# Decoder layer on eight cores: the first residual sum made from the turned x by float32 transposes into PSUM

**Profiler page.** The page is one execution under the profiler, slowest core; times in us unless marked ns, Lnnn a source line. Parts: engine busy times, 40 slices in busy tenths (PEclk is TensorE's granted clock), DMA queues, the critical chain, the costliest instruction groups (busy, mean ns, idle before and its releaser), DMA issues.

```text
span 130.0 us, 2973 instructions; the slowest of 8 cores (129.3 to 130.0 us)
## 1 busy us (share of the span) xinstructions
PE 122.1 (94%) x1115; PEld 82.4 (63%) x1115; DVE 94.7 (73%) x227; ACT 77.5 (60%) x165; POOL 37.2 (29%) x45
## 2 busy tenths in 40 slices
PE   5989999999999899989999999999999999999960
PEld 2356688878898897246666445564456776864830
DVE  6277758994995649999999999999897351422771
ACT  3110995937822422368676969687878698972410
POOL 2003379456868730300005000002500134001431
PEclk9999999999999999999999999999999999999998
DMA  2999999200046930438002100000000000000022
GB/s 63 161 324 347 287 330 316 83 0 0 3 129 149 242 90 0 127 88 195 9 1 71 37 1 0 21 6 0 3 1 8 1 5 0 0 5 0 0 81 80
DMA packets 6327, 10.60 MB, mean 82 GB/s; under 512 B 906, under 2 KB 3242, under 8 KB 6314
## 3 DMA queue, kind: packets, MB, share of 16 engines
q1 hardware_dynamic: 6090, 9.90, 26.7%
q0 software_dynamic: 224, 0.52, 1.4%
HBM read 6.68 MB, written 0.52 MB: 55 GB/s over the span
## 4 chain that ended last, share of the span: by engine, by line
PE 79%; DVE 10%; DMA 4%; issue 2%; POOL 2%; POOLq 0%; ACT 0%; SPq 0%
PE ps_exp L513 23%; PE ps_work L513 19%; PE ps_av L513 13%; PE ps_wide L513 10%; PE ps_max L513 7%; DMA qw<-a_wk 4%; DVE mx L1140 4%; PE ps_work L516 3%; PE ps_exp L516 1%; DVE st L1084 1%; PE ps_max L516 1%; POOL rs L1285 1%; DVE x L1102 1%; DVE big L1205 1%; PE ps_work L701 1%
## 5 line engine op out<-in xcount | busy, mean ns | idle before, releaser
L952 ACT ACTIVATE probs<-ps_exp 128x512 f32<-128x512 f32 x64 | 35.8, 594 | 8.7 <-PE ps_exp L513 8.0
L1140 DVE TENSOR_REDUCE mx<-ps_wide 128x1 f32<-128x512 f32 x43 | 28.2, 682 | 0.8 <-PE ps_wide L513 0.4
L513 PE MATMUL ps_exp<-QS,KS 98*128 98x128 bf16 (+1 forms) x192 | 23.5, 238 | 0.0
L513 PEld LDWEIGHTS ps_exp<-QS,KS 98*128 98x128 bf16 x192 | 13.4, 97 | 10.4 <-issue 3.8
L513 PE MATMUL ps_av<-probs,vX 128*17 128x128 f32 (+1 forms) x384 | 18.8, 311 | 0.0
L513 PE MATMUL ps_wide<-KS,QS 96*128 96x512 bf16 x51 | 17.1, 381 | 0.1
L1140 DVE TENSOR_REDUCE mx<-ps_max 128x1 f32<-128x512 f32 x21 | 14.4, 683 | 0.6 <-PE ps_max L513 0.4
L513 PEld LDWEIGHTS ps_av<-probs,vX 128*17 128x17 f32 x384 | 8.4, 96 | 6.9 <-issue 4.4
L1285 POOL TENSOR_TENSOR rs<-var,minus_half 128x1 f32<-128x1 f32 (+1 forms) x6 | 3.7, 609 | 31.3 <-DVE var L1091 31.3
L1295 POOL DMA_DIRECT2D QS<-q_part x6 | 3.4, 567 | 20.7 <-ACT q_part L835 20.7
L513 PE MATMUL ps_max<-KS,QS 96*128 96x512 bf16 x25 | 8.9, 381 | 0.0
(11 more groups left out here) (209 smaller groups left out, 258.3 us busy)
## 6 DMA issues: line engine op xcount, KB each, us to landing
KS<-k_part SPq DMA_DIRECT2D x6, 256.0 KB, 3.9
k_part<-x_turned SPq DMA_DIRECT2D x2, 256.0 KB, 5.2
qw<-a_wk SPq DMA_DIRECT2D x2, 256.0 KB, 6.2
probs<-a_wv SPq DMA_DIRECT2D x1, 512.0 KB, 8.3
qw<-a_wq SPq DMA_DIRECT2D x1, 512.0 KB, 9.2
probs<-v_twice SPq DMA_DIRECT2D x1, 512.0 KB, 10.4
v_b_raw<-v_b SPq DMA_DIRECT2D x1, 512.0 KB, 10.7
x_s<-x SPq DMA_DIRECT2D x1, 512.0 KB, 12.0
```

Of the source, the lines that this page charges most:

```text
L513: return nc.tensor.matmul(dst, lhsT, rhs, start=start, stop=stop, **kw)
L952: nc.scalar.activation(probs[:, k % 8, :], psum.tile(name)[:], ACT.Exp).then_inc(psum.frees(name), 1)
L1140: nc.vector.tensor_reduce(mx[:, u, m:m + 1], psum.tile(name)[:, 0:N], axis=AX.X, op=ALU.max)\
```

**Timings so far.**

| | us |
|---|---|
| median of 3 executions | 132.81 (132.41 to 133.12) |
| span of the profiled execution, slowest core (first to last instruction) | 130.0 |
| spans of its 8 cores | 129.3 to 130.0 |
| PE busy | 122.1 (94%) |
| DVE busy | 94.7 (73%) |
| ACT busy | 77.5 (60%) |
| POOL busy | 37.2 (29%) |
| DMA moved | 10.60 MB |

**Computes.**

```python
q, k, v = x @ Wq, x @ Wk, x @ Wv
q = softmax(q, over the 64 dimensions of a head) * SCALE
k = softmax(k, over the 512 tokens)
context = einsum('bhdn,bhen->bhde', k, v)
out = einsum('bhde,bhdn->bhen', context, q)
x = layernorm(x + out @ Wo + bo)          # the first residual sum
x = layernorm(x + cross_attention(x, ctx)) # 16 heads of 16, float32 softmax
x = layernorm(x + ffn(x))                  # low-rank, gelu between
```

**Patch.**

`x` is loaded once, turned. POOL adds bo to the turned copy, in which it is one number per partition, in two halves, each after DVE has taken the low part from it. The step `o t` opens its bank with two float32 transposes of 128 x 128 in place of the identity product of 256 columns. The turned x gets a buffer of its own in place of the one it shared with `k_part`, `x1b` lies in `x1`, and the row of bo is no longer loaded 128 times over: 640 KB less in all.

```diff
-    load_wv, load_wvc, load_wq, load_v1, load_x, load_wkc, ones, load_c, ...
+    load_wv, load_wvc, load_wq, load_v1, load_rows, load_wkc, ones, load_c, ...
...
-        row_s = sb("row_s", [P, 3, D])
-        bo_a, bo_c, b2_s = (row_s[:, i, :] for i in range(3))
+        row_s = sb("row_s", [P, 2, D])
+        bo_c, b2_s = (row_s[:, i, :] for i in range(2))
+        bo_a = sb("bo_a", [P, C])
...
-        x_s = sb("x_s", [P, T, D])
+        x_raw = sb("x_raw", [P, C, N])
...
-        x_raw = k_part[:].rearrange("p k c n -> p (k c n)").bitcast(F32)[:, 0:C * N]...
-        x1b = x_s
+        x1b = x1
...
-            def load_x():
-                load(x_s[:], x_v, x_loaded)
+            def load_rows():
+                load(bo_a[:], a_bo_turned, bo_loaded)
                 load(row_s[:], rows, rows_loaded)
...
             def o(t):
...
                 pe.wait_ge(*psum.read(("qT", t)))
-                pe.wait_ge(resid_ready, 1)
-                mm(ps[:, 0:D], ident[:], x1[:, t, :], True, False)
+                if t == 0:
+                    pe.wait_ge(resid_ready, C)
+                for c in range(C):
+                    mm(ps[:, tile(c)], x_raw[:, c, tile(t)], ident[:], c == 0, False, is_transpose=True)
...
             def residual():
-                pool.wait_ge(x_loaded, 16)
-                pool.wait_ge(rows_loaded, 16)
-                add_row(x1[:], x_s[:], bo_a, T).then_inc(resid_ready, 1)
+                pool.wait_ge(bo_loaded, 16)
+                for c in range(C):
+                    pool.wait_ge(tok_lo, c + 1)
+                    nc.gpsimd.tensor_tensor(x_raw[:, c, :], x_raw[:, c, :], bo_a[:, c:c + 1].broadcast_to([P, N]), ALU.add)\
+                        .then_inc(resid_ready, 1)
...
             def x1b_row(ch):
-                for t in chunk_tiles(ch):
-                    pool.wait_ge(*psum.read(("o", t)))
+                if ch == 0:
+                    pool.wait_ge(rows_loaded, 16)
+                pool.wait_ge(*psum.full(("x1T", ch)))
                 add_row(x1b[:, span(ch), :], x1[:, span(ch), :], bo_c, len(CHUNK_TILES[ch])).then_inc(x1b_ready, 1)
```

More of the change, by code:

```diff
@@ L164 @@
 SP_ORDER = steps("""
-    load_wv, load_wvc, load_wq, load_v1, load_x, load_wkc, ones, load_c, load_woc, load_wo, load_wqc, kX 1, qX 0, qlo 0,
+    load_wv, load_wvc, load_wq, load_v1, load_rows, load_wkc, ones, load_c, load_woc, load_wo, load_wqc, kX 1, qX 0, qlo 0,
     qX 1, turn_max 0, turn_max 1, qlo 1, load_ffn, turn_max 2, turn_max 3, turn_max 4, qX 2, turn_max 5, turn_max 6,
@@ L214, in frees, with decoder_layer @@
         return self.sem_read[self.place[name][0]]
-def decoder_layer(nc, x, x_turned, c_turned, a_wq, a_wk, a_wv, a_wo, c_wq, c_wk, c_wv, c_wo, rows, u1, v1_twice, v1_b1, u2, v2,
+def decoder_layer(nc, x_turned, c_turned, a_wq, a_wk, a_wv, a_wo, c_wq, c_wk, c_wv, c_wo, rows, a_bo_turned, u1, v1_twice, v1_b1, u2, v2,
                   out):
-    x_v = x.rearrange("(p t) d -> p t d", t=T)
     out_v = out.rearrange("(p t) d -> p t d", t=T)
@@ L277, in decoder_layer @@
         c_raw = oN[:].rearrange("p t d -> p (t d)").rearrange("p (c n) -> p c n", c=C)
-        x_raw = k_part[:].rearrange("p k c n -> p (k c n)").bitcast(F32)[:, 0:C * N].rearrange("p (c n) -> p c n", c=C)
-        x1b = x_s
+        x1b = x1
         after_v = v_s.rearrange("p t n -> p (t n)")
@@ L284, in decoder_layer @@
         oT = after_v[:, T * D:T * D + C * NC].rearrange("p (c n) -> p c n", c=C)
-        x2T = x_raw
+        x2T = k_part[:].rearrange("p k c n -> p (k c n)").bitcast(F32)[:, 0:C * N].rearrange("p (c n) -> p c n", c=C)
         st2, mv2, var2, rs2 = sb("st2", [P, T, 6]), sb("mv2", [P, T, 2]), sb("var2", [P, T]), sb("rs2", [P, T])
@@ L321, in decoder_layer @@
         xT_loaded, wk_loaded = sems("xT_loaded", C), sems("wk_loaded", C)
-        x_loaded, c_loaded, rows_loaded, ffn_loaded, stored = (sem(n) for n in (
-            "x_loaded", "c_loaded", "rows_loaded", "ffn_loaded", "stored"))
+        bo_loaded, c_loaded, rows_loaded, ffn_loaded, stored = (sem(n) for n in (
+            "bo_loaded", "c_loaded", "rows_loaded", "ffn_loaded", "stored"))
         wq_loaded, wv_loaded, wo_loaded, wkc_loaded, wvc_loaded, wqc_loaded, woc_loaded, v1_loaded, v1_b1_loaded = (
@@ L503, in norm3 @@
                 sp.dma_start(out_v[:, t, :], x2[:, t, :]).then_inc(stored, 16)
-            run(SP_ORDER, {"load_wkc": load_wkc, "load_c": load_c, "load_wv": load_wv, "load_wq": load_wq, "load_x": load_x,
+            run(SP_ORDER, {"load_wkc": load_wkc, "load_c": load_c, "load_wv": load_wv, "load_wq": load_wq, "load_rows": load_rows,
                            "load_wo": load_wo, "load_wqc": load_wqc, "load_wvc": load_wvc, "ones": ones_rows, "load_v1": load_v1,
@@ L1354 @@
         "c_wk": second_twice(by_dimension(whole["c_wk"])), "c_wv": second_twice(whole["c_wv"]), "c_wo": by_row_tile(whole["c_wo"]),
-        "rows": np.stack([np.stack([whole[row] for row in ("a_bo", "c_bo", "b2")])] * P),
+        "rows": np.stack([np.stack([whole[row] for row in ("c_bo", "b2")])] * P),
+        "a_bo_turned": whole["a_bo"].reshape(C, P).T,
         "u1": np.stack([by_row_tile(whole["u1"])] * 2, axis=2), "v1_twice": np.concatenate([whole["v1"]] * 2), "v1_b1": b1_rows,
@@ L1361 @@
         x, context = whole["x"][core], whole["context"][core]
-        own = {"x": x, "x_turned": by_row_tile(turned(x)), "c_turned": second_twice(turned(context))}
+        own = {"x_turned": by_row_tile(turned(x)), "c_turned": second_twice(turned(context))}
         arrays.append({name: np.ascontiguousarray(a) for name, a in (own | shared).items()})
```

**Predicted.** The prediction took the chain of waits around the change to lie on TensorE, then pass through POOL's power. Taking 0.55 us off 132.81 us gave 132.26 us, predicted as 132.3 us, range 131.6 to 133.1 us.

**Effect.** The edit saved 1.1% of the run time.

| | before | after |
|---|---|---|
| median, us | 132.97 (4 executions) | 131.29 (130.8 to 131.98, 4 executions) |
| ratio, 95% interval | | 0.9892 [0.9853, 0.9931] |
| profiled execution: its own time / span of its slowest core, us | not recorded / 130.0 | 131.98 / 130.1 |
| DMA moved, MB | 10.60 | 9.95 |

Two later measurements of the same kernel, each beside new executions of the kernel before, gave 0.9909 [0.9872, 0.9946] and 0.9937 [0.9903, 0.9971]. Ratios and means leave out executions in which one die ran slower; the ratio 0.9892 is that of the means 131.34 us and 132.78 us, 1.44 us apart, without the 134.03 us among the four times of before, which the median of 132.97 us holds. Over all three, the mean was 131.66 us (21 executions) against 132.74 us (44 executions of before, from the two later measurements): 1.08 us less, with a standard error of 0.14 us.

What follows compares the result with a forecast made beforehand.

Steps and rivals of the forecast that it cites:

- two float32 transposes cost less than the identity product: Head of each residual tile on TensorE: 0.22 us instead of 0.45 us, 0.23 us less per tile, 0.9 us in all four.
- POOL holds back part of it: After tile 2: POOL busy with K until 41.75 us, so the power starts at 41.78 instead of 42.10 us, gaining 0.32 us.
- The first maximum comes sooner: DVE's maxima after tile 3: start 0.55 us sooner, the fixed order of steps behind carrying this to the end.
- everything else stays: Whole kernel: only the 0.55 us before the maxima comes off, 132.81 - 0.55 = 132.26 us.
- The loads: Loads of x and the rows that go away: save nothing directly, since no wait on the chain ends on them.
- POOL's sum with bo: POOL's residual sum, 2.94 us before: two halves of about 1.3 us, ending over 13 us before tile 0.
- The way to slower: Opening transposes not overlapping neighbours' weight loads: 0.45 us more per tile, 134.6 us; chance of slower by over 0.5%: 0.14.

**Why the time fell by more than was predicted.**

The forecast was 132.3 us with a range of 131.6 to 133.1 us; measured were 131.29 us, below the range. The forecast named a gain of 0.55 us; the first measurement showed 1.44 us between the means, all measurements together 1.08 us, with a standard error of 0.14 us. Two causes are shown: the cheaper head of each residual tile, 0.48 us, which is the main one, and 0.25 us behind the last instruction. The rest, about 0.35 us, stays open: no stretch of the traces shows it. The changed kernel did not come sooner to its first residual matmul (34.85 us against 34.66 us before, means of eight cores), and scatter of the cores' starts or a small cost of the loads are the candidates.

- **The main cause: two float32 transposes cost less than the identity product.** The forecast took 0.45 us for the product and 0.22 us for the pair, 0.23 us less per tile. In the chain, two tiles fell from 3.70 to 3.33 us and the third from 1.86 to 1.65 us: 0.19 us per tile for the first two, 0.2 us for the third. Right in kind and nearly in size: with 1.40 us for the 12 products, the pair costs 0.25 to 0.27 us at the head of a tile, where the forecast had half of four transposes in a row, 0.22 us. With the identity product alone put back, the tiles took 3.71 and 1.87 us again, the whole kernel 132.44 us against 131.66 us, and nothing of the gain inside the span was left (mean span 129.79 us, 129.81 us in the kernel before beside it).
- **POOL holds back part of it.** The forecast let tile 2 end 0.7 us sooner and the power -1/2 of its norm, which POOL makes, start only 0.32 us sooner, since POOL is busy with K until then. Tile 2 ended 0.57 us sooner, the power started 0.29 us sooner, on all eight cores, 0.1 us behind POOL's pass. The forecast missed one detail: the power waits for DVE's addition of epsilon, which now falls into that pass of POOL, takes 0.45 us in place of 0.17 us, on every core, and ends 0.02 us after the pass. The power starts 0.08 us after this addition in both kernels. So POOL's pass holds the power by way of DVE too; beside the wait for POOL itself that can make at most the 0.1 us between the pass and the power. The Trainium skill, GPSIMD Engine Reference, section "1. Specifications", says that the two engines share their SBUF interfaces and that some DVE instructions contend with GpSimd there; the trace agrees, 0.45 us inside the pass and 0.17 us outside.
- **The first maximum comes sooner.** This is DVE's first row maximum of the cross attention. Forecast 0.55 us, traced 0.48 us on every core (0.51 us against the kernel with the identity product back), and the fixed order behind it carried it to the end: from the start of that maximum to the end of the last matmul it is 76.66 us before and 76.52 us after, as means of eight cores that scatter by 0.7 us before.
- **The step that failed: everything else stays.** The forecast took "132.81 - 0.55" as its sum, with no term outside the chain. But 0.25 us were gained behind the last instruction, where no row of the profile lies. The time exceeded the longest span by 2.04 to 2.14 us in the kernel before and by 1.79 to 1.89 us in the changed one. With nothing changed in the kernel before but POOL's sum made by two instructions, so that POOL's program has 59 instructions in place of 58, the surplus was 1.82 to 1.88 us. So this quarter of a microsecond has nothing to do with transposes or loads: it comes with one more instruction on POOL. In the semaphore updates behind the last instruction, one step takes 0.29 us in the kernel before and 0.04 us in the changed one, on every core. Why the closing sequence takes longer behind 58 than behind 59 was not tried. The Trainium skill, Runtime: NRT & Kernel Launch, section "The launch sequence", describes a barrier of all engines and a reset of semaphores behind each kernel. The trace agrees: it records updates until 2.22 us after the last instruction, and 1.97 us in the changed kernel.
- **The loads.** The forecast gave them nothing. Put back alone they gave 0.9956 [0.9928, 0.9983] once and 0.9935 [0.9906, 0.9965] the second time, when the changed kernel had 0.9909 and 0.9937. In the means this kernel had 131.97 us, 0.31 us more than the changed kernel, with a standard error of 0.15 us. That they cost nothing is not shown, only that anything over about half a microsecond is not there. POOL's sum with bo, forecast as two halves of 1.3 us, took 1.5 us each and still ended 13 us before it was needed.
- **The range.** With 0.25 us added, the forecast would have been 132.0 us, and the pooled ratio, 131.66 / 132.74 = 0.9918, times 132.81 us is 131.7 us, just inside the range. The first measurement lay lower, at 131.29 us, so a part of the miss is the scatter of four executions. The spans of one execution differ by 1.9 us between cores that run the same program, in large part because the first weights land at different times, and the slowest core counts; medians of four executions then move by some tenths, and the range of 0.7 us below the forecast did not allow for that.
- **The way to slower did not come.** The forecast feared that a transpose at the head of an accumulation would not overlap with its neighbours, and put the time at 134.6 us for it (half of the 1.8 us would have given 133.7 us, not the 133.3 us that it named). In the timeline the products start 0.13 us after the pair of transposes does, where with the identity product they start 0.25 us after it. What is lost at the joint is at most the 0.05 us per tile between the 0.27 and 0.22 us above.

**What to carry to other kernels.**

A residual that lies turned in SBUF can open a PSUM accumulation by transposes, which saved 0.19 us per tile of 1.85 us here against an identity product. Before the saving is added up, look for the in-order engine that the chain passes through next: POOL's pass over K let 0.29 us of 0.57 us through. And when effects of half a microsecond are sought in a program of eight cores, compare the distance between two fixed instructions inside each core, and set time minus span beside it, since neither the spans nor the profile's rows hold all of the time.

**What the runs showed of the hardware.**

- The time behind the last instruction is not one constant of the chip: 2.09 us with 58 instructions on POOL, 1.83 to 1.86 us with 59 (means by kernel and measurement), whatever else was changed.
- A DVE instruction of 0.17 us (128 x 2 float32 in SBUF) took 0.45 us when it fell into POOL's pass over 128 x 512, and ended 0.02 us after it. The aggregation of the statistics (BATCH_NORM_AGGREGATE), in the same pass, kept its 0.18 us.
- Of one program on eight cores, one waited for its first weights until 6.92 us and another had them before 5.8 us; at the first residual matmul the two were 1.97 us apart, and that distance stayed to the end (spans of 130.1 and 128.2 us).
